# Fourteen identity products ahead of the first corner product of each chunk

### What is the reference?

```python
def step(S, inp):
    qt, kt, vt, gt, bt = inp
    S = S * jnp.exp(gt)[..., None, None]
    pred = jnp.einsum('bhk,bhkv->bhv', kt, S)
    S = S + jnp.einsum('bhk,bhv->bhkv', kt, (vt - pred) * bt[..., None])
    o = jnp.einsum('bhk,bhkv->bhv', qt, S)
    return (S, o)
S0 = jnp.zeros((Bb, H, HD, HD), jnp.float32)
_, y = jax.lax.scan(step, S0, (tm(q), tm(k), tm(v), tm(g), tm(beta)))
...
x = x + attn(layernorm(x), ...)     # conv, silu and l2norm ahead of the scan, rms norm, gate and W_o behind it
x = x + ffn(layernorm(x), ...)      # 128 -> 512 -> 512 -> 128
```

### What does the change do?

In each chunk, for q = 0 alone, `corner_first` now asks for its PSUM pair before it waits for `vt_in`, and between the two it issues 14 products of the 128x128 identity with itself into the first 128 columns of that pair. Nobody reads them; the corner products that follow write the same bank anew.

```diff
+            def idle_products(ps, count):
+
+                for _ in range(count):
+                    mm(ps[:, 0:128], ident[:], ident[:], start=True, stop=True)
+
             def corner_first(at, q):
 
+                ps = halves(fill(f"M{q}", at))
+                if q == 0:
+                    idle_products(pair(f"M{q}", at), 14)
                 pe.wait_ge(vt_in, at.c * 96 + 96)
-                ps = halves(fill(f"M{q}", at))
                 settled()
```

### Where does the old version spend its time?

The page is one execution under the profiler, slowest core; times in us unless marked ns, Lnnn a source line. Parts: engine busy times, 40 slices in busy tenths (PEclk is TensorE's granted clock), DMA queues, the critical chain, the costliest instruction groups (busy, mean ns, idle before and its releaser), DMA issues.

```text
span 1990.0 us, 58780 instructions
## 1 busy us (share of the span) xinstructions
PE 1510.7 (76%) x24864; PEld 1165.4 (59%) x24864; DVE 902.7 (45%) x1749; ACT 760.4 (38%) x1130; POOL 1000.6 (50%) x1236
## 2 busy tenths in 40 slices
PE   3355588888878788787878788786878878886885
PEld 2242466757566466656656575665657565765675
DVE  6454444444444544453454445344454444444312
ACT  1333343434435344343524344442433444352332
POOL 3004765564564555465464547447355645646521
PEclk9756678777878887787888787787887778688978
DMA  7902303113130402203040210314031131303120
GB/s 160 92 3 45 75 24 73 31 24 69 31 79 25 86 25 43 55 20 80 24 85 25 71 28 20 78 27 83 24 76 31 21 70 31 78 25 61 25 40 6
DMA packets 230482, 97.93 MB, mean 49 GB/s; under 512 B 201792, under 2 KB 216384, under 8 KB 229952
## 3 DMA queue, kind: packets, MB, share of 16 engines
q1 hardware_dynamic: 230208, 93.99, 23.2%
HBM read 68.26 MB, written 25.70 MB: 47 GB/s over the span
## 4 chain that ended last, share of the span: by engine, by line
PE 59%; DVE 14%; issue 11%; DMA 6%; ACT 5%; SPq 4%; POOL 1%; DVEq 0%; ACTq 0%; POOLq 0%
PE pair L571 11%; PE conv_bank L563 5%; PE pair L637 5%; PE pair L598 5%; DVE cv L1144 4%; PE pair L579 4%; PE pair L704 3%; PE pair L687 3%; PE pair L624 3%; PE pair L742 3%; PE pair L723 3%; PE pair L660 3%; DMA turned_scratch<-turned 3%; DVE decay L1170 2%; PE pair L587 2%
## 5 line engine op out<-in xcount | busy, mean ns | idle before, releaser
L1144 DVE SCALAR_TENSOR_TENSOR cv<-conv_bank,conv_sb,cv 128x256 f32<-128x256 f32 x768 | 316.4, 476 | 187.7 <-ACT cv L888 187.6
L563 PE MATMUL conv_bank<-xc,w_qk_sb 128*128 128x268 f32 x512 | 175.3, 472 | 153.5 <-DVE cv L1144 148.8
L475 POOL TENSOR_TENSOR inverse<-inverse,outer 128x31 f32<-128x31 f32 (+15 forms) x496 | 271.9, 548 | 38.9
L473 POOL TENSOR_TENSOR outer<-blocks,inverse 128x31 f32<-128x31 f32 (+15 forms) x496 | 264.5, 533 | 52.9 <-DMA blocks<-blocks_scratch 16.8
L479 POOL TENSOR_TENSOR state<-state,cum 128x1024 f32<-128x1024 f32 x32 | 61.9, 1934 | 358.4 <-PE pair L660 358.4
L571 PE MATMUL pair<-w_v_sb,xc 128*64 128x512 f32 x1024 | 228.0, 598 | 0.0
L563 PEld LDWEIGHTS conv_bank<-xc,w_qk_sb 128*128 128x128 f32 x512 | 100.1, 216 | 206.1 <-DVE cv L1144 174.3
L449 POOL TENSOR_TENSOR qk<-qk,cum 128x1024 f32<-128x1024 f32 x64 | 168.9, 2658 | 17.1 <-issue 9.4
L439 POOL TENSOR_TENSOR diagw<-scan_start,w_tok 128x1024 f32<-128x1024 f32 x32 | 60.8, 1901 | 218.3 <-DVE decay L1170 102.0
L888 ACT ACTIVATE cv<-conv_bank,conv_sb 128x256 f32<-128x256 f32 x256 | 113.0, 474 | 130.7 <-PE conv_bank L563 112.4
L598 PE MATMUL pair<-ones,sq 64*64 64x1 f32 x4096 | 103.5, 221 | 66.1 <-issue 55.3
(11 more groups left out here) (138 smaller groups left out, 2726.7 us busy)
## 6 DMA issues: line engine op xcount, KB each, us to landing
decay<-decay_scratch SPq DMA_DIRECT2D x64, 256.0 KB, 4.9
cum<-cum_scratch SPq DMA_DIRECT2D x64, 256.0 KB, 3.9
blocks<-blocks_scratch SPq DMA_DIRECT2D x16, 512.0 KB, 6.6
inverse_scratch<-inverse SPq DMA_DIRECT2D x16, 512.0 KB, 6.0
V<-inverse_scratch SPq DMA_DIRECT2D x64, 128.0 KB, 3.8
blocks_scratch<-Lt_lo SPq DMA_DIRECT2D x32, 128.0 KB, 2.8
blocks_scratch<-Lt_hi SPq DMA_DIRECT2D x32, 128.0 KB, 3.3
turned_scratch<-turned SPq DMA_DIRECT2D x16, 256.0 KB, 6.9
```

The costliest lines, as they stand in the source:

```text
L473: link(tt(part, blocks[:, 0:r, r:r + 1].broadcast_to([LANES, r, w]), inverse[:, r:r + 1, r:BLK].broadcast_to([LANES, r, w]), ALU.mult), 2 * n)
L475: link(tt(inverse[:, 0:r, r:BLK], inverse[:, 0:r, r:BLK], part, ALU.subtract), 2 * n + 1)
L563: mm(bank_a[n % 2][:, 0:B * CW], w_qk_sb[:, 128 * n:128 * n + 128], xc[:, at.par, :, :].rearrange("p b t -> p (b t)"), start=True, stop=Tr ...
L1144: ins = stt(c4, bank_a[k][:, 0:B * CW].rearrange("p (b t) -> p b t", t=CW)[:, :, tap:tap + C], conv_sb[:, n, tap:tap + 1], c4, ALU.mult, A ...
```

### What were the times without the change?

| | before |
|---|---|
| time, median of 3 runs | 1984.13 us (1983.98 to 1985.87) |
| profiled execution: its own time / its span | 1991.78 us / 1990.0 us |
| TensorE (PE) busy | 1510.7 us, 76% |
| VectorE (DVE) busy | 902.7 us, 45% |
| GpSimd (POOL) busy | 1000.6 us, 50% |
| ScalarE (ACT) busy | 760.4 us, 38% |
| mean granted TensorE clock | 0.804 of full speed |
| chain that ended last | PE 59%, DVE 14%, issue 11%, DMA 6%, ACT 5% |

### What happened to the run time?

Change in run time: +0.8%.

| | before | after |
|---|---|---|
| time, median of 6 runs each | 1985.0 us (1983.65 to 1992.07) | 2000.42 us (1996.12 to 2008.08) |
| ratio after / before | | 1.008, 95% interval 1.0054 to 1.0106 |
| profiled execution: its own time / its span | 1991.78 / 1990.0 us | 1996.12 / 1994.4 us |
| TensorE (PE) busy | 1510.7 us | 1522.9 us |
| mean granted TensorE clock | 0.804 | 0.835 |

The kernel is slower by 0.8%, some 15 us (2000.42 - 1985.0), although TensorE has the full clock for more of the time.

What follows compares the result with a forecast made beforehand. The prediction took TensorE to bound the kernel, with the corner stage at half clock. A cost of 59 us less a return of 82 us gave -23 us, so 1961 us, with a range of 1925 to 2012.

Steps and rivals of the forecast that it cites:

- Where the change acts: Corner stage of each chunk: TensorE bounds the kernel there, carrying most of the stage in the chain of waits, at half clock.
- The cost: Ahead of the corner products: 14 identity products take about 5.4 us, little hidden; start about 3.7 us later, 59 us in all.
- The clock comes back within the products: In the identity products ahead of the corner stage: the full clock returns within them, as it does in the solve products.
- The clock holds for most of the stage: Corner stage after the identity products: full clock lasts through most of it, returning 5.1 us a chunk, 82 us in all.
- the 7 that the prediction took as the most: Corner stage wholly at full clock: 16.8 to 9.5 us, some 7 us a chunk, 112 us in all, as the most.
- The strongest way to the other side: Corner stage: 32x32 products drop the clock after the first; only about 32 us return, time 2011 us; slower had chance 0.35.

### Why was the prediction wrong?

The prediction was 1961 us, 1.2% faster, as the sum of a cost of 59 us and a return of 82. The kernel takes 2000 us, 0.8% slower. The main cause: the 14 identity products of each chunk cost 45 us on the path, and the corner stage that they are to speed up (from the first corner product to the last product of the inverse with the values, the solve products) gave only 26.5 us back, since the clock did not hold through it.

- **Where the change acts** was right: TensorE bounds the kernel there. With 10 small products in their place, which hold TensorE for a while and leave the clock low, the time ahead of the corner stage grew by 32.3 us in all and the kernel by 31.4, so time put there reaches the end in full.
- **The cost** was put at 5.4 us of products a chunk less the old wait for V, 3.7 us a chunk and 59 us in all. It measured 45.1 us: the products take 3.3 to 5.2 us, since the clock comes back sooner than I took from the solve products (0.9 to 3.8 us after the convolution ahead of them, in the 14 chunks that have one). The direction and the reading of the wait for V, the loaded inverses, were right; the size was too high by 14 us, which by itself made the forecast too slow, not too fast.
- **The clock comes back within the products**: right, in all 14 chunks in which they met the low clock. In the last two chunks they begin at the full one and end 4.4 and 2.0 us before V arrives; the clock falls within 1.6 us of the first corner product, and the stage is as slow as ever (20.9 and 21.2 us).
- **The clock holds for most of the stage, 5.1 us a chunk, 82 us in all**: this is the step that failed. The stage got 26.5 us shorter, 1.7 us a chunk. In the 14 chunks the stage takes 261.7 us. A chunk that kept the full clock to its end, in the kernel with six products more in the middle of the stage, shows what was there to be had: 15.9 us less 1.5 for those products, 14.4 us, or 202 for 14 chunks. Against the 20.6 us of before that is some 6 us a chunk, near the 7 that the prediction took as the most; what failed is how much of it is kept. The missing 60 us have two parts: stops of TensorE, 22.5 us in the trace of the changed kernel, and 99 us that still run at the low clock, to which the remaining 37 are put down. The 37 are a difference; at the rates of the solve products (1.97 us a set against 1.15) the 99 us would cost 41.
- **The stops** were not in the prediction at all. At the full clock the 32x32 and 64x64 products are used up faster than TensorE's instructions arrive: it stops for 0.3 to 1.9 us, up to twice a chunk and then 125 MATMULs apart, and goes on 2.2 to 2.6 us after a 16 KB packet of its instructions has begun. In the kernel before, at the low clock, the same packets always came in time. The Trainium skill, "Runtime: NRT & Kernel Launch", section "Instruction fetch mechanics", has the stream refilled in 16 KiB blocks of 256 instructions and calls the cost of crossing a block mostly hidden. The trace agrees with the size (16,384 bytes); the cost is hidden here in the kernel before, whose stage runs at the low clock (no stop over 0.2 us), and is not in the changed kernel (22.5 us).
- **The strongest way to the other side** (the small 32x32 products let the clock fall again, only 32 us come back, 2011 us) is what happened, with 26.5 us back, though not after the first of them but 5 to 12 us into the stage; slower had a chance of 0.35. The row to weigh more was that of the corner stage before the change: TensorE was busy there for 6.08 of 6.40 us at the low clock, so a busy engine alone does not raise the clock, and need not hold it.

What shows that the return, and not the cost, decides: with both corner products written as half as many of 64 columns, the same 14 products cost the same 43 us ahead of the stage, but the stage got 94.7 us shorter in the profiled executions, and the kernel went from 1975.2 to 1936.8 us by the medians. And with six identity products more in the middle of the stage, which cost 1.5 us each time, the kernel of the change went back to the time of before (ratio 0.9977, interval 0.9949 to 1.0005).

What stays open is how much of the fall of the clock inside the stage is due to the small products themselves and how much to the stops. In one chunk of the changed kernel it fell with no stop over 0.16 us, so stops are not needed for it. With six identity products more in the middle of the stage it fell in all 11 chunks with a stop of 0.5 us or more and in none of the 3 with a shorter one or none, so there the fall goes with the stops. With every second corner product left out, at 32 columns, the low clock in the stage was 68.3 us and the stops 15.8, and the run did not tell the two apart.

### What carries over to other kernels?

Idle products ahead of a wait are paid, less that wait, where the wait is shorter than they are, so compare them with the wait of that place (1.7 us a chunk here, against 3.3 to 5.2), and count as a return only the work behind them that keeps the clock. Look at the granted clock through a stretch in which the engine is busy with small products: if it never rises there, it may not hold there either. And before counting on a full clock, work out the instructions per microsecond that it will ask for; fewer products of more columns, which here put other values into the corner, turned the same idle products from a loss of 15 us into a gain of 38.

### What did the runs show of the hardware?

- TensorE stops for its own instructions. In the corner stage at the full clock 64 MATMULs of 64x64 take 1.16 us and 32 of 32x32 take 0.69 us; it stops there for up to 1.9 us, 125 MATMULs apart where a chunk has two stops, and goes on 2.2 to 2.6 us after a 16 KB instruction packet has begun. In the kernel before, at the low clock (1.99 and 1.07 us), it never stops for them in that stage; soon after a fall of the clock it still can, for 0.41 us in one chunk.
- The clock fell from 2.4 to 1.2 GHz while TensorE was busy for 5.10 of 5.70 us with 32x32 and 64x64 products and never idle for over 0.16 us. The Trainium skill, "TensorE: Matmul & The Clock Gate", section "HAM oscillation — how this bites in real kernels", puts the loss of the clock, in the kernel that it describes, down to the engine's waits for data; here it was lost without one.
- Ten products with a 32x32 corner of the identity, one behind the other for 3.4 us and more, never raised the clock (281.1 us low in the stage against 280.0); 14 with the whole of it did in all 14 chunks that were at the low clock.
